# Three layer normalizations of a token group: from VectorE's subtract and multiply to ScalarE's scale and shift

**Trace summary.** The page is one execution under the profiler, slowest core; times in us unless marked ns, Lnnn a source line. Parts: engine busy times, 40 slices in busy tenths (PEclk is TensorE's granted clock), DMA queues, the critical chain, the costliest instruction groups (busy, mean ns, idle before and its releaser), DMA issues. The chain is left out here.

```text
span 1052.2 us, 18953 instructions
## 1 busy us (share of the span) xinstructions
PE 777.7 (74%) x5998; PEld 701.2 (67%) x5998; DVE 850.4 (81%) x1468; ACT 511.1 (49%) x1145; POOL 678.9 (65%) x729
## 2 busy tenths in 40 slices
PE   0545547777787786687696778666249999999998
PEld 0545336666676675576585667565139999999998
DVE  7996249999999999999999999998685565565652
ACT  2101267755765666656566566743005443354431
POOL 4863135775876965967858768773246677787773
PEclk9999969898897898997897997988659999999999
DMA  4011101000001001001001000000213423433311
GB/s 140 1 42 42 41 1 31 1 1 24 29 1 40 14 2 51 1 1 51 2 10 40 0 10 30 2 20 1 100 30 126 125 87 122 143 87 131 109 56 29
DMA packets 36563, 46.68 MB, mean 44 GB/s; under 512 B 14118, under 2 KB 27324, under 8 KB 36226
## 3 DMA queue, kind: packets, MB, share of 16 engines
q1 hardware_dynamic: 28994, 32.94, 9.7%
q0 software_dynamic: 6912, 12.66, 4.0%
q10 hardware_dynamic: 576, 0.13, 0.1%
HBM read 33.57 MB, written 11.81 MB: 43 GB/s over the span
## 5 line engine op out<-in xcount | busy, mean ns | idle before, releaser
L988 DVE TENSOR_TENSOR_SCAN hs<-da,h,bank 128x256 f32<-128x256 f32 x512 | 338.9, 720 | 9.8 <-PE bank L1192 6.8
L1210 PE MATMUL bank<-ident,hs 128*128 128x128 f32 x1024 | 165.2, 310 | 111.8 <-DVE yt L1003 108.6
L1210 PEld LDWEIGHTS bank<-ident,hs 128*128 128x128 f32 x1024 | 132.6, 159 | 141.5 <-DVE hs L988 117.4
L835 ACT ACTIVATE da<-dt,neg_a 128x256 f32<-128x256 f32 x512 | 216.7, 503 | 8.6 <-issue 8.5
L724 POOL TENSOR_SCALAR bx<-dtxt,bc 128x512 f32<-128x512 f32 x256 | 185.8, 742 | 10.6 <-ACT dtxt L943 8.6
L1192 PE MATMUL bank<-ident,bx 128*128 128x128 f32 x1024 | 158.3, 307 | 3.9 <-POOL bx L724 3.9
L1192 PEld LDWEIGHTS bank<-ident,bx 128*128 128x128 f32 x1024 | 139.9, 162 | 6.5 <-issue 3.8
L1789 PE MATMUL bank<-w2s,hts 128*112 128x256 f32 x1152 | 139.3, 281 | 0.0
L1789 PEld LDWEIGHTS bank<-w2s,hts 128*112 128x112 f32 x1152 | 135.4, 175 | 0.1
L1774 PE MATMUL bank<-xes,w1s 128*128 128x306 f32 (+1 forms) x768 | 117.0, 314 | 5.2 <-DVE xes L1615 5.2
L1774 PEld LDWEIGHTS bank<-xes,w1s 128*128 128x128 f32 x768 | 115.6, 192 | 5.5 <-issue 5.5
(11 more groups left out here) (257 smaller groups left out, 1154.9 us busy)
## 6 DMA issues: line engine op xcount, KB each, us to landing
w<-in_c_fc SPq DMA_DIRECT2D x8, 1024.0 KB, 5.4
w<-in_c_proj SPq DMA_DIRECT2D x8, 1024.0 KB
k_scr<-k_sb SPq DMA_DIRECT2D x8, 256.0 KB, 2.5
x_res<-xn SPq DMA_DIRECT2D x8, 256.0 KB, 2.3
k_res<-k_in SPq DMA_DIRECT2D x8, 256.0 KB, 2.3
out<-h SPq DMA_DIRECT2D x8, 256.0 KB, 2.5
xt_scr<-xt SPq DMA_DIRECT2D x8, 256.0 KB, 2.3
k_in<-k_scr SPq DMA_DIRECT2D x60, 32.0 KB, 2.2
```

The costliest lines, as they stand in the source:

```text
L835: ins = a(da[:, n % 4, k, :], dt[:, s, k, :], ACT.Exp, scale=neg_a[:, k, n:n + 1])
L988: ins = v.tensor_tensor_scan(hs[:, n % 2, k, :], da[:, n % 4, k, :], bank[2 * (n % 2) + k // 2][:, (k % 2) * GT:(k % 2 + 1) * GT], h0[:, k ...
L1210: last = nc.tensor.transpose(bank[4 + c][:, k * P:(k + 1) * P], hs[:, n % 2, k, c * P:(c + 1) * P], ident[:, :])
```

**Starting point.**

| | before |
|---|---|
| median of 3 runs | 1049.27 us (1048.73 to 1051.35) |
| profiled execution, own time | 1054.05 us |
| profiled execution, span | 1052.2 us |
| VectorE (DVE) busy | 850.4 us, 81% |
| TensorE (PE) busy | 777.7 us, 74% |
| GpSimd (POOL) busy | 678.9 us, 65% |
| ScalarE (ACT) busy | 511.1 us, 49% |

**Computes.**

```python
def _layernorm(x, axis=-1, eps=1e-05):
    m = jnp.mean(x, axis=axis, keepdims=True)
    v = jnp.var(x, axis=axis, keepdims=True)
    return (x - m) / jnp.sqrt(v + eps)

# in _mamba_fwd(x): xc, z, dt, Bs, Cs are projections of x, D_INNER = 512, D_STATE = 16
dA = jnp.exp(jnp.einsum('bld,dn->bldn', dt, A))
dBx = jnp.einsum('bld,bln,bld->bldn', dt, Bs, xc)
h = dA_t * h + dBx_t                          # the scan over tokens
y = jnp.moveaxis(ys, 0, 1) + D * xc
out = (y * jax.nn.silu(z)) @ out_proj_w.T
o = out + residual                            # residual = x
return (o - mu) / jnp.sqrt(var + 1e-05) * ln_gamma + ln_beta

# the whole
h = h + _L0_attn_ref(_layernorm(h, axis=-1), ...)     # first normalization: xn; second: o
h = h + _L0_ffn_ref(_layernorm(h, axis=-1), ...)      # third: xt
```

**Patch.** The three normalizations of all groups, xn, o (named `ln2` in the code) and xt, are made by ScalarE as `Identity(scale * x + bias)` with the root as scale and a shift `-mean * root` as bias, one of each per token. GpSimd makes the shift, one instruction per chunk of 128 tokens, behind each root. The turns of xn and xt stay 1 and 8; that of o goes from 5 (VectorE) to 6 (ScalarE). The last group's o and xt stay with VectorE.

```diff
+            shift = [sa(f"shift{i}", [P, CH]) for i in range(2)]
...
-                act=dict(xnt=1, xin=(2, 4), silu=(5, 5), xd=6, ...),
-                dve=dict(stats1=0, xn=1, conv=(3, 4), fix=9, dt=10, yg=(1, 2), o=5, ln2=5, stats3=7, xt=8),
+                act=dict(xn=1, ln2=6, xt=8, xnt=1, xin=(2, 4), silu=(5, 5), xd=6, ...),
+                dve=dict(stats1=0, conv=(3, 4), fix=9, dt=10, yg=(1, 2), o=5, stats3=7, xt=8),
...
@@ GpSimd, inverse_root
-                    g_.tensor_tensor(rstd[which][:, :], rstd[which][:, :], half_neg[:, 0:CH], ALU.pow).then_inc(done, 1)
+                    g_.tensor_tensor(rstd[which][:, :], rstd[which][:, :], half_neg[:, 0:CH], ALU.pow).then_inc(root_ready[which], 1)
+                    pool.wait_ge(root_ready[which], value)
+                    apart(pool)
+                    for c in range(CH):
+                        ins = g_.tensor_scalar(shift[which][:, c:c + 1], mv[which][:, c, 0:1], rstd[which][:, c:c + 1], -1.0, ALU.mult, ALU.mult)
+                    ins.then_inc(done, 1)
...
@@ ScalarE
+                def norm(which, dst, src, c):
+                    return a(dst[:, c, :], src[:, c, :], ACT.Identity, scale=rstd[which][:, c:c + 1], bias=shift[which][:, c:c + 1])
+
                 def project(g, s, n):
+                    if n == turn["xn"]:
+                        wait(act, copied_x, 16 * g)
+                        act.wait_ge(rstdp_ready, g + 1)
+                        for c in range(CH):
+                            norm(0, xn, k_in, c).then_inc(xn_ready, 1)
...
                 def finish(g, s, n):
+                    if n == turn["ln2"] and not at_end(g):
+                        act.wait_ge(rstdt_ready, 2 * g + 1)
+                        for c in range(CH):
+                            ins = norm(1, o, o, c)
+                        ins.then_inc(ln2_ready, 1)
+                    if n == turn["xt"] and not at_end(g):
+                        act.wait_ge(rstdt_ready, 2 * g + 2)
+                        wait(act, xt_stored, 16 * g)
+                        for c in range(CH):
+                            norm(1, xt, h1, c).then_inc(xt_ready, 1)
...
@@ VectorE, project and finish: the same three pieces taken out
-                    if n == turn["xn"]:
-                        wait(dve, copied_x, 16 * g)
-                        wait(dve, pu_took, NPU * (g - 1) + 1)
-                        dve.wait_ge(rstdp_ready, g + 1)
-                        for c in range(CH):
-                            norm(0, xn, k_in, c).then_inc(xn_ready, 1)
...
-                    if n == turn["ln2"]:
-                        dve.wait_ge(rstdt_ready, 2 * g + 1)
-                        for c in range(CH):
-                            ins = norm(1, o, o, c)
-                        ins.then_inc(ln2_ready, 1)
...
-                    if n == turn["xt"]:
-                        dve.wait_ge(rstdt_ready, 2 * g + 2)
-                        for c in range(CH):
-                            norm(1, xt, h1, c).then_inc(xt_ready, 1)
```

More of the change, by code:

```diff
@@ L561, in vit_tower_kernel @@
              tu_act, gated, mvt_ready, rstdt_ready, ln2_ready, h1_ready, xt_ready, h1_stored, xt_stored, dve_p, dve_t,
-             pool_step, rstdp_step, rstdt_step, w_fix, turn_ends, waits_apart) = sems(
+             pool_step, rstdp_step, rstdt_step, rootp_ready, roott_ready, w_fix, turn_ends, waits_apart) = sems(
                 "ld_k u_half one_u_half lnw_half dve_front cls_stored kb_ready end_step end_gate end_top edge_ready mvp_ready rstdp_ready xn_ready copied_x copied_k pu_ready pu_took tap0_ready "
@@ L566, in vit_tower_kernel @@
                 "tu_act gated mvt_ready rstdt_ready ln2_ready h1_ready xt_ready h1_stored xt_stored dve_p dve_t "
-                "pool_step rstdp_step rstdt_step w_fix turn_ends waits_apart")
-            rstd_step = [rstdp_step, rstdt_step]
+                "pool_step rstdp_step rstdt_step rootp_ready roott_ready w_fix turn_ends waits_apart")
+            rstd_step, root_ready = [rstdp_step, rstdt_step], [rootp_ready, roott_ready]
             DVE_P_STEPS, DVE_T_STEPS = 5, 2
@@ L572, in vit_tower_kernel @@
                 pool=dict(rstdp=1, tap0=(3, 4), one_u=9, rel=9, dtx=11, merge=1, gate=3, rstd2=6, h1=6, rstd3=7),
-                act=dict(xnt=1, xin=(2, 4), silu=(5, 5), xd=6, dtv=(7, 8), u=8, lnw=9, dtxt=(12, 13), xtt=9, logit=10),
-                dve=dict(stats1=0, xn=1, conv=(3, 4), fix=9, dt=10, yg=(1, 2), o=5, ln2=5, stats3=7, xt=8),
+                act=dict(xn=1, ln2=6, xt=8, xnt=1, xin=(2, 4), silu=(5, 5), xd=6, dtv=(7, 8), u=8, lnw=9, dtxt=(12, 13), xtt=9, logit=10),
+                dve=dict(stats1=0, conv=(3, 4), fix=9, dt=10, yg=(1, 2), o=5, stats3=7, xt=8),
                 pe=dict(xnt=1, inproj=(2, 3, 4, 5), xd=5, dtv=(6, 7), bc=9, dtxt=(12, 13), ygt=(1, 1), out=4, xtt=9, logit=10))
```

**Outcome.** Faster: a run takes 0.65% less time than it did.

| | before | after |
|---|---|---|
| median of 4 runs | 1049.69 us (1048.73 to 1051.35) | 1042.51 us (1041.87 to 1044.49) |
| ratio | | 0.9935, 95% interval 0.9911 to 0.9959 |
| profiled execution, own time / span | 1054.05 / 1052.2 us | 1044.49 / 1042.7 us |
| VectorE busy | 850.4 us | 831.1 us |
| ScalarE busy | 511.1 us | 533.1 us |

The kernel is 7 us faster, where 27 were forecast. The profiled execution of the kernel before took 4.4 us more than its median, that of the kernel after 2.0 us more than its own, so the two traces lie 9.5 us apart and the medians 7.2.

What follows compares the result with a forecast made beforehand. VectorE was taken to bound the stage: 31.8 us leaving it, less 4 us of give-back and 0.6 us for the opening, made about 27 us, so 1022 us was predicted, range 1014 to 1036.

Steps and rivals of the forecast that it cites:

- VectorE bounds the groups: 240 to 400 us: VectorE is busy 152.87 of 160 us, so what leaves it should leave the time.
- Both engines have over 30% free: ScalarE and GpSimd can take the added work: some 21 us on ScalarE, about 0.5 us with handover on GpSimd.
- The scans should mostly not notice: At o, xdt starts near 404.5 instead of 401.45; TensorE waits a microsecond or so, da tiles run a state ahead.
- give-back: 4 us taken off the expected gain for in-order waits on other engines and for shorter slack everywhere.
- the sum: Gain on VectorE: xt 10.4, xn 7.8, o 5.1 and its wait for o's root 8.5, together 31.8 us.
- ready about when ScalarE arrives: For xn and xt the root comes about as ScalarE needs it; only o waits, from 401.4 to about 403.5.
- 480 taken from a neighbour: Each of the 42 to 44 added ScalarE instructions takes about 0.48 us, some 21 us in all.
- 190 was taken from another small GpSimd instruction: Two tiny GpSimd instructions per root at 0.19 us each, about 0.5 us with their handover.

**Why the prediction was wrong.**

**VectorE bounds the groups: right on average, wrong in the turns that mattered.** VectorE was busy 95% of a stretch of two groups, and the forecast let nearly everything taken off it come off the time. It had 4.59 us per group taken out (three pairs of normalizations and a wait for the root of 1.21 us), and a group became only 1.48 us shorter, 74.93 to 73.45. The main cause: in turns 6 to 9 the work of the other engines was ready less than 1 us before VectorE used it, and the change made GpSimd's part of it late. Before, GpSimd's `ww` (1 + exp(-|v|) of the next group's projections, which VectorE needs in turn 9) was done 0.60 to 0.97 us before VectorE used it; afterwards VectorE waited up to 1.43 us per group for it, 8.6 us in all. From the statistics of o to the use of `ww` 3.48 us were taken out and 0.71 arrived (19.49 to 18.78 us). In the last 16 turns, where no projections of a next group are woven in, 2.68 of the same 3.48 arrived.

**"Both engines have over 30% free": the step that failed.** This is the mean over a group. Where the change acts, GpSimd's in-order queue ran for 14.5 us without a gap over 0.21 us, from its first instruction on the normalized o to the end of `ww`. The change had lengthened this path by two shifts, with their handovers some 0.7 us each, and by ScalarE's slower pair for o (1.09 us where VectorE took 0.73). The stretch then took 18.77 to 18.79 us in each of six groups; before it had taken 19.10 to 19.77. Leaving 1.27 us of other GpSimd work out there (the addition of the norm's beta) moved the kernel before by nothing (ratio 0.9991, 0.9971 to 1.0011; the stretch stayed at 19.49 us). In the changed kernel, with ScalarE's normalization of o moved behind xdt, it brought the stretch from 18.76 to 17.96 us and the time from 1041.88 to 1037.33 us. That shows that the queue became a limit through the change.

**"The scans should mostly not notice" that xdt is late.** xdt is the first piece of a second chain, in which TensorE and ScalarE make the input of `ww`. The timing was foreseen: ScalarE waited for root and shift (2.19 us in one group) and xdt started 3.2 us late, though it was ready. It was priced wrongly. VectorE noticed it in a wait of 0.62 us for a bank every group, and the chain from xdt to exp ended only 0.57 us before `ww` began. This chain and GpSimd's queue were of nearly the same length, so that neither repair alone gave much: with o's normalization behind xdt 0.6 us, with the shift left out 2.6 us, with both 6.3 us (1036.25 us). In the mean stretch from o's statistics to the use of `ww` these were 0.02, nothing and 0.9 us. The give-back allowed for in the sum was 4 us; at the end of the last scan 11.4 of the expected 31.8 us had arrived, so it was 20. Nor was the root of xn "ready about when ScalarE arrives": over the groups ScalarE waited 10.7 us for it and its shift (1.0 us for xt's); what this cost was not tested.

**Sizes.** ScalarE's instructions took 592 ns one by one, not the 480 taken from a neighbour, but a pair took 1.09 us as they overlap. The Trainium skill ("ScalarE: Activation LUTs", What ACT_TABLE_LOAD costs) says that an immediate scale and bias cost 186 ns plus 0.833 ns per element, and each per-token operand about 93 ns more, an estimate of 585 ns for 256 elements and two such operands; the traces agree, with 592 measured. A shift took 268 ns, where 190 was taken from another small GpSimd instruction. These are small beside the miss.

**The ends.** VectorE's waits for the root in the last group's end grew by 0.7 us twice, since it now waits for a shift that it doesn't use. This was not in the sum: after the last scan the kernel lost 1.9 us of the 11.4 that it was ahead, and these two waits are 1.4 of it.

**What the clock adds, and what stays open.** With both repairs and 1.27 us less GpSimd work the stretch took 17.50 us in the mean, where the kernel before less the 3.48 us would be 16.0. The mean is of two sorts. Three of six groups took 16.23 to 16.46 us, with TensorE's granted clock at 0.89 or 0.90 over the stretch, so there nearly all had arrived. The other three took 18.26 or 18.27 us at a clock of 0.63 to 0.72; in them VectorE waited 0.3 to 0.7 and 1.0 us for banks of transposes, eight of which took 1.97 us where they take 1.10 in a group that took 16.23 us. That speaks for the slow transposes as what holds the rest. Why the clock differed from group to group no run shows, and none changed it by itself. Of xn's 1.11 us, 0.62 arrived; VectorE's wait for the convolution's first tap grew from 2.5 to 4.3 us, which no run tested. With o alone returned to VectorE, which then waited 1.91 us per group for root and shift, the kernel took 1050.50 us, as long as before the change: without o's move, and the wait that it removes, none of the measured gain is left.

**What to carry to other kernels.**

An engine that is 95% busy isn't the bound of every stretch: before work is taken off it, read for each stretch how long before its use each input from another engine was ready, and count little more gain there than that. Work moved onto a "free" engine with an in-order queue should stand behind whatever is ready at that point; and where two chains are nearly equal, one repair tested alone can show next to nothing of its worth.

**What the runs showed of the hardware.**

TensorE's granted clock was 0.50, the lower of the two levels (1.2 of 2.4 GHz), throughout 401.4 to 409.4 us of the kernel without the shift, behind a wait of 2.82 us for xdt. Eight transposes took 1.97 us there and 1.04 at the full clock.

```profile
401.40:409.40 8.00, 7.39 (x29) 6.15 (x29) 6.50 (x13) 3.77 (x10) 7.56 (x10) 0.50 0.12 41
```

In the kernel before, the clock was 0.59 over 404.0 to 412.4 us and 1.00 behind it. TensorE had waited 4.13 us for VectorE ahead of the bundles at 407.1 us, and the two bundles of transposes there took 1.94 and 1.91 us, about 0.9 us each beyond those at full clock. With both repairs and less GpSimd work the granted clock parted the groups: 18.3 us from o's statistics to the use of `ww` at 0.63 to 0.72, 16.2 to 16.5 at 0.89 or 0.90. Where GpSimd's queue was the limit it didn't: with the change and o's normalization behind xdt this stretch took 18.74 us at a clock of 0.64 and 18.75 at 0.91.

VectorE's normalizations took 411 ns for o and 782 for xt in the kernel before, the same operation and shape; in every group xt ran beside GpSimd's bx and yp, and o while GpSimd did nothing. The Trainium skill ("SBUF — State Buffer", Who interferes with whom) says that a VectorE tensor_scalar in a two-port mode and GpSimd shut each other out of a shared port pair; the two durations fit that, though no run isolated it and no row shows in which mode these instructions ran.
